# SiLU of tile 2 ahead of the first GELUs, a split product, and two last roots in one

**Profile.** How to read it: one execution, slowest core, us unless ns; L and a number is a source line. 1 busy time by engine, 2 the same in 40 slices (tenths; PEclk the granted TensorE clock), 3 DMA queues, 4 the chain that set the end, 5 groups by cost and what they waited for, 6 DMA issues and landing times.

```text
span 105.2 us, 2119 instructions; the slowest of 8 cores (101.8 to 105.2 us)
## 1 busy us (share of the span) xinstructions
PE 81.8 (78%) x706; PEld 53.6 (51%) x706; DVE 71.6 (68%) x205; ACT 72.1 (69%) x109; POOL 53.0 (50%) x115
## 2 busy tenths in 40 slices
PE   6999999897878968888979989987879325966200
PEld 6997799776424434545425533553537123755100
DVE  1001356974799978418678895477899999999920
ACT  5001012594996799879798998559997999998240
POOL 7801155962256886069385075027440167486760
PEclk9999999999999999999999999999995885589995
DMA  1799951222852212333218400000000000000033
GB/s 55 172 109 316 395 230 50 81 76 80 254 195 75 56 53 73 104 85 92 12 14 252 142 0 0 6 0 0 3 0 0 0 0 0 0 0 0 6 103 103
DMA packets 8654, 8.39 MB, mean 80 GB/s; under 512 B 2241, under 2 KB 7362, under 8 KB 8386
## 3 DMA queue, kind: packets, MB, share of 16 engines
q1 hardware_dynamic: 8642, 8.23, 27.4%
HBM read 5.59 MB, written 0.52 MB: 58 GB/s over the span
## 4 chain that ended last, share of the span: by engine, by line
DVE 43%; PE 32%; issue 11%; ACT 5%; POOL 4%; DVEq 1%; POOLq 0%; ACTq 0%
PE score L665 6%; PE pv L765 6%; DVE w_raw L1263 5%; DVE toph L1266 5%; PE misc L778 4%; DVE hz L1255 4%; PE score L707 2%; ACT probs L528 2%; PE score L839 2%; DVE q L1112 2%; DVE q_rot L1077 2%; DVE y L1295 2%; DVE stats L1300 2%; PE misc L698 2%; DVE q_rot L1079 2%
## 5 line engine op out<-in xcount | busy, mean ns | idle before, releaser
L528 ACT ACTIVATE probs<-score 128x1024 f32<-128x1024 f32 x32 | 31.1, 1040 | 3.9 <-PE score L748 3.9
L765 PE MATMUL pv<-probs,v_cols 128*32 128x256 f32 x256 | 17.1, 385 | 3.1 <-ACT probs L528 2.2
L665 PE MATMUL score<-ones_mean 128*128 128x128 f32 x56 | 12.4, 383 | 1.0 <-DVE ones_mean L1310 1.0
L665 PEld LDWEIGHTS score<-ones_mean 128*128 128x128 f32 x56 | 11.4, 288 | 2.5 <-DVE ones_mean L1310 1.0
L765 PEld LDWEIGHTS pv<-probs,v_cols 128*32 128x32 f32 x256 | 6.9, 109 | 9.4 <-ACT probs L528 4.7
L406 POOL TENSOR_TENSOR rstd<-var,minus_half 128x1 f32<-128x1 f32 x7 | 3.9, 553 | 7.4 <-DVE var L1059 7.1
L748 PE MATMUL score<-q_stack,k_stack 32*128 32x256 f16 x128 | 6.7, 273 | 0.6 <-issue 0.6
L440 POOL TENSOR_SCALAR w_raw<-w_raw,w_inv 128x1024 f32<-128x1024 f32 x4 | 4.4, 1128 | 4.5 <-DVE w_inv L1166 4.5
L340 POOL TENSOR_TENSOR x_s<-x_s,bo_attn_s 128x256 f32<-128x256 f32 x4 | 3.1, 784 | 6.3 <-ACT bo_attn_s L602 5.3
L854 PE MATMUL score<-eye,shared 128*128 128x128 f16 x24 | 2.5, 249 | 4.6 <-DVE shared L1281 3.0
L508 ACT COPY v_cols<-score 128x128 f32<-128x128 f32 x8 | 1.8, 284 | 5.8 <-PE score L714 5.8
(11 more groups left out here) (176 smaller groups left out, 212.7 us busy)
## 6 DMA issues: line engine op xcount, KB each, us to landing
w_raw<-w1t SPq DMA_DIRECT2D x1, 1024.0 KB, 9.5
k_stack<-k_parts SPq DMA_DIRECT2D x16, 64.0 KB, 2.0
q_stack<-q_parts SPq DMA_DIRECT2D x16, 64.0 KB, 1.9
w_raw<-w2t SPq DMA_DIRECT2D x1, 1024.0 KB, 5.8
attn_w_s<-attn_w SPq DMA_DIRECT2D x2, 256.0 KB, 4.5
ln_g_s<-ln_g SPq DMA_DIRECT2D x1, 512.0 KB, 4.4
ln_b_s<-ln_b SPq DMA_DIRECT2D x1, 512.0 KB, 5.6
out<-x SPq DMA_DIRECT2D x4, 128.0 KB, 2.3
```

Source lines behind the costliest of these rows:

```text
L528: nc.scalar.activation(probs[n % RING][:, :, :], score[n % SCORE_PAIRS][:, :, :], ACT.Exp, scale=SCALE).then_inc(exped, 1)
L665: nc.tensor.matmul(bank[:, 0:P], ones_mean[:, :], ones_mean[:, :], start=True, stop=True)
L765: last = nc.tensor.matmul(pv[ROWS * i:ROWS * i + ROWS, j // 2, :], v_cols[t][:, half, QUAD * j + i, :], weights, start=(half == 0 and j % ...
```

**Old kernel.**

| What | Value |
|---|---|
| Time, median of 3 runs | 107.31 us (106.92 to 107.44) |
| Profiled execution, its own time | 106.93 us |
| Its span, slowest core (core 0) | 105.2 us |
| Spans of the eight cores | 101.8 to 105.2 us |
| Busy PE / DVE / ACT / POOL | 81.8 / 71.6 / 72.1 / 53.0 us |
| Chain that ended last: DVE / PE / issue / ACT / POOL | 43% / 32% / 11% / 5% / 4% |
| Chain from 60 us on, hidden norm on DVE (L1263, L1266, L1255) | 11.0%, 10.7%, 8.1% |
| SiLU (L555), x4 | 1117 ns each |
| Median time from issue to landing of a store of the output | 2.3 us |

**Computes.**

```python
x = _layernorm(x + attention(x))
x = _layernorm(x + cross_attention(x, ctx_2048))

h = silu(bitlinear158(x, w1, b1))          # 256 -> 1024
h = gelu(h, approximate=False)
h = layer_norm(h, ln_g, ln_b)              # over 1024
y = bitlinear158(h, w2, b2)                # 1024 -> 256
x = _layernorm(x + y)

def bitlinear158(x, w, b):
    xq = act_quant(rms_norm(x))            # 8 bits, one scale for each row
    wq = weight_quant(w)                   # -1, 0, 1 times one scale
    return einsum('bsd,od->bso', xq, wq) + b
```

**Modification.** ScalarE: `silu(2)` stands before `gelu(0)`, and `gelu(2)` before `silu(3)`. TensorE: the two halves of `up(1)` are parted, with `turn_back` of tile 3 between them. VectorE: `second_norm(2)` stands before `keep_tokens(1)`. At the end, GpSimd takes variances, roots and drifts of tiles 0 and 1 in one set of instructions of two columns, and tile 2 goes the way of tile 3: its last norm is on VectorE, not on ScalarE.

```diff
@@ store of the output (SP)
-                if t < TILES - 1:
+                if t < 2:
                     sp.wait_ge(out_made, t + 1)
                 else:
-                    sp.wait_ge(last_out_made, 1)
+                    sp.wait_ge(last_out_made, t - 1)
@@ GpSimd, in third_power(t)
-                power(t, var3_made, var3, rstd3, rstd3_made)
-            def drift(t):
-                pool.wait_ge(rstd3_made, t + 1)
-                nc.gpsimd.tensor_scalar(drift3[:, t:t + 1], mv3[:, t, 0:1], rstd3[:, t:t + 1], -1.0, ALU.mult,
-                                        ALU.mult).then_inc(drift3_made, 1)
+                pool.wait_ge(var3_made, 2)
+                nc.gpsimd.tensor_tensor(rstd3[:, t:t + 1], var3[:, t:t + 1], minus_half[:, :], ALU.pow).then_inc(rstd3_made, 1)
+            def first_two_thirds():
+                pool.wait_ge(mv3_made, 2)
+                nc.gpsimd.tensor_scalar(var3[:, 0:2], mv3[:, 0:2, 1], 1.0, EPS, ALU.mult, ALU.add).then_inc(var3_made, 1)
+                nc.gpsimd.tensor_scalar(drift3[:, 0:2], mv3[:, 0:2, 0], -1.0, 0.0, ALU.mult, ALU.add).then_inc(mean3_turned, 1)
+                pool.wait_ge(var3_made, 1)
+                nc.gpsimd.tensor_tensor(rstd3[:, 0:2], var3[:, 0:2], minus_half[:, :].to_broadcast([P, 2]),
+                                        ALU.pow).then_inc(rstd3_made, 1)
+                pool.wait_ge(mean3_turned, 1)
+                pool.wait_ge(rstd3_made, 1)
+                nc.gpsimd.tensor_tensor(drift3[:, 0:2], drift3[:, 0:2], rstd3[:, 0:2], ALU.mult).then_inc(drift3_made, 1)
@@ GpSimd, order
-            for t in range(TILES - 1):
-                third_power(t)
-                drift(t)
+            first_two_thirds()
+            third_power(2)
@@ ScalarE, order
             silu(0)
             keep_rows(TILES - 1)
             silu(1)
+            silu(2)
             gelu(0)
             gelu(1)
             sum_deviations(0)
             sum_deviations(1)
-            silu(2)
+            gelu(2)
             silu(3)
-            gelu(2)
             gelu(3)
...
-            for t in range(TILES - 1):
+            for t in range(2):
                 third_norm(t)
@@ TensorE, order (up(t) is now prepare_up(t), up_half(t, 0), up_half(t, 1))
             turn_o(last)
-            up(1)
+            prepare_up(1)
+            up_half(1, 0)
             turn_back(last)
+            up_half(1, 1)
             project_out(last)
@@ VectorE, order
             second_sum(2)
+            second_norm(2)
             keep_tokens(1)
             last = TILES - 1
             scale_o(last)
-            second_norm(2)
             second_sum(last)
             keep_tokens(2)
             second_norm(last)
...
+            third_norm(2)
             third_norm(last)
```

More of the change, by code:

```diff
@@ L184, in build @@
         const_made, v_zeroed, eye16_made = sem("const_made"), sem("v_zeroed"), sem("eye16_made")
-        ones_made = sem("ones_made")
+        ones_made, mean3_turned = sem("ones_made"), sem("mean3_turned")
         abs_summed, step_made, w_round, w_held, w_quant = (
@@ L568, in third_norm @@
             def third_norm(t):
-                act.wait_ge(drift3_made, t + 1)
+                act.wait_ge(drift3_made, 1)
                 nc.scalar.activation(finished[t][:, :], y3[t][:, :], ACT.Identity, bias=drift3[:, t:t + 1],
@@ L825, in up, with prepare_up @@
             def up(t):
-                pair = score[(2, 0, 1, 2)[t]]
+                prepare_up(t)
+                up_half(t, 0)
+                up_half(t, 1)
+            def prepare_up(t):
                 after(pe, xq_t_kept, t + 1)
@@ L834, in up, with up_half @@
                     pe.wait_ge(silu_made, 1)
[L835 to L841, removed]
+            def up_half(t, half):
+                pair = score[(2, 0, 1, 2)[t]]
+                columns = slice(512 * half, 512 * half + 512)
+                nc.tensor.matmul(pair[:, half, :], u_t[t][:, :], b1_rows[:, columns], start=True, stop=False)
+                for m in range(2):
+                    last = nc.tensor.matmul(pair[:, half, :], xq_t[t][:, m, :], w1q[:, m, columns], start=False,
+                                            stop=(m == 1))
+                if half == 1:
+                    last.then_inc(up_made, 1)
             def turn_hidden(t):
@@ L1304, in third_norm @@
             def third_norm(t):
-                dve.wait_ge(rstd3_made, t + 1)
+                dve.wait_ge(rstd3_made, t)
                 nc.vector.tensor_scalar(finished[t][:, :], y3[t][:, :], mv3[:, t, 0:1], rstd3[:, t:t + 1], ALU.subtract,
```

**Estimate beforehand.** From 76 us to the end VectorE's gapless hidden-layer work was taken to bound the kernel, so the first centring's start and the final root's wait count. 107.31 + 2.9 - 0.95 = 109.3 us, slower, within 108.3 to 110.0.

**After the run.** The edit cost 3.3% of the run time.

The changed kernel is slower: 110.42 us, median of 7 runs (110.07 to 110.90), against 107.31 us before (7 runs, 106.72 to 107.97). The ratio is 1.0333, with a 95% interval of 1.0300 to 1.0366.

A forecast was written before the change was run, and what follows sets the result against it.

The forecast's parts named there:

- The main cause: ScalarE: SiLU of tile 2, waiting for products ending at 74.69 us, holds back GELU of tile 0, which ends at 78.2.
- the stretch from the last norm to the end: Stores behind the last norm: the prediction gave no term for them.
- the wait for the first root: First root behind VectorE's first centring: raises the delay from 2.8 us to about 2.9.
- The first centring: VectorE's centring of tile 0 on the hidden layer: starts near 78.85 us, 2.8 us later.
- The tail: GpSimd's last root starts near 100.37 us, not 101.33, with tiles 0 and 1 done together: 0.95 us won.
- The strongest way to the other side: Tile 2's products end by 71.3 us, only the tail counts: 106.4 us; chance of faster 0.08.

**Why the prediction was right in its direction and too small in its size.**

**The main cause.** SiLU of tile 2 ahead of the first GELU makes ScalarE wait for products that come too late: SiLU of tile 1 ended at 70.60 us (69.49 + 1.11), the products of tile 2 at 73.94 (73.34 + 0.60). So ScalarE stands idle for 3.37 us, the first GELU starts at 76.41 us and not at 72.22, and VectorE, the engine that sets the end from here on, idles 2.65 us where it had no gap. With ScalarE's old order put back in the changed kernel the time was 106.82 us beside 107.24 before; with the new order alone in the kernel before it was 111.58 beside 107.14. The prediction named this cause and the direction, and both held. The time was forecast as 109.3 us, at most 110.0, and came out at 110.42. Two steps failed: the stretch from the last norm to the end, which the sum left out, and the wait for the first root, which was taken far too small. Four terms make the difference, counted from VectorE's sum of tile 2, which lies ahead of all that was changed; the first three on core 0, the stores as medians of the eight cores.

- *The first centring, forecast 2.8 us later.* It starts 2.39 us later (13.20 to 15.59). The forecast took it that the split product of tile 1 and the earlier norm of tile 2 would cancel. They did not: the sum of tile 3 came 0.36 us sooner (7.79 to 7.43), because turning the attention output back no longer stood behind the second half of that product (it began 5.70 us after the sum of tile 2, 68.20 - 62.50, and not 6.21, 69.10 - 62.89), while the earlier norm of tile 2 delayed VectorE's step ahead of it by only 0.09 us (5.10 to 5.19). The products of tile 2 came 0.36 us sooner with it, where the forecast had them no earlier. The term was too large by 0.4.
- *The first root behind it, forecast as 0.1 us more.* This step failed: it cost 0.84 (the hidden norm of tile 0 moved by 3.23, the centring by 2.39). GpSimd's variance of 128 values fell beside VectorE's second centring and took 1.20 us in place of 0.21. With the centring of tile 1 moved out of the way it took 0.19 us, and the norm started 1.01 us sooner. The forecast carried over a duration from a stretch where VectorE had only small instructions, though the trace of before already had the next variance stretched to 0.47 us beside a centring. The Trainium skill (SBUF — State Buffer, section Who interferes with whom) says that a VectorE instruction with two SBUF inputs contends with a GpSimd one that reads SBUF, over shared ports that are held as an exclusive lock; this trace agrees, as the 1.20 us end 0.06 us after the centring.
- *The tail, forecast to win 0.95 us.* Up to the last norm it did: 1.23 us from the last variance to the end of that norm, where it was 2.18.
- *The stores, not in the sum at all.* This step failed too, and more plainly: the forecast let the end of the kernel move with the last norm. Before, the span ended 2.90 us behind the last norm, and now 3.74 us behind it, so 0.84 of the 0.95 is given back. With the old tail put back in the changed kernel the last norm ended 0.94 us later, the span ended 0.60 us sooner behind it, and the time was 110.58 us, the same within its interval. What kept its length in the traces is the stretch from the issue of the second of the four stores to the end, a median of 4.45 us before and 4.54 now: that store landed a median of 3.05 us after its issue before and 3.24 now, and the others behind it. Before, it was issued 1.57 us ahead of the end of the last norm, and now 0.74 us ahead. Counted from the sum of tile 2 its issue moved by 3.13 us on core 0 (37.87 to 41.00), as far as the end of the kernel; with the old tail put back it is issued at 41.11, so the joined root of the first two tiles brought it only 0.1 us. No run moved that store alone, so this is read from traces and not tested.

Sum: 2.39 + 0.84 - 0.95 + 0.84 = 3.1 us, as measured, where 2.9 - 0.95 = 1.95 had been forecast. The strongest way to the other side, that an earlier quantised tile 2 would be multiplied so early that GELU of tile 0 is not held back, did not occur: counted from the sum of tile 2, the last of its products began at 10.84 us and not at 11.20, just the 0.36 by which the sum of tile 3 came sooner. Of the two moves in ScalarE's order only the early SiLU costs: with GELU of tile 2 alone put back behind SiLU of tile 3, every stage on core 0 stayed within 0.01 us. The time of that kernel, 109.76 us with a spread from 108.63 to 110.97, does not settle this by itself.

What stays open is why the second store takes about 3 us to land, where the first took a median of 1.81 us before, and with it how much the closer issues of the four stores add. Before, the first and the last were issued 2.9 to 3.4 us apart, now 1.3 to 1.4 us on five cores and 2.4 to 2.8 on the three others, where a stretched issue held up the last one. Issuing the last store from ScalarE shortened its issue to 0.37 us and did not bring the end forward, so it isn't the issuing list. On core 4 of the changed kernel the DMA engines stand almost idle for three slices of 0.25 us ahead of the last store, so there at least it isn't the bandwidth of the transfers either.

**What to carry to other kernels.**

An instruction moved ahead in an engine's list holds up all behind it until its own input has come: before moving it, compare when that input ends with when the instruction that it overtakes could have started, and carry the difference to the engine that sets the end. A shorter chain ahead of the last stores is worth only what the stores let through, so read the time from the last computed value to the end of the span as a stage of its own, and look in it for the store that the end follows, which need not be the last one issued. And a short GpSimd instruction that took 0.2 us at one place can take 1.2 at another, where VectorE runs a long one with two inputs beside it: before moving work, look at what will stand beside it.

**What the runs showed of the hardware that was not expected.**

GpSimd's variance of 128 values took 0.19 to 0.22 us beside an idle or lightly used VectorE, in the kernel before and the changed one, and up to 1.20 us beside a `scalar_tensor_tensor` of 128x1024. On all eight cores every GpSimd mean, mean square or variance of 128 values that began under such an instruction ended 0.05 to 0.16 us after it (23 before, 32 in the changed kernel). One that began together with it kept 0.19 us (both at 81.73 us in the changed kernel). Beside VectorE's reduction, which reads one input, GpSimd's work on 128 values kept its 0.19 us (at 83.41 us in the changed kernel, while the reduction ran from 83.05 to 84.27).

Four stores of 128 KB issued within 1.4 us landed a median 3.1 us after issue on core 4, where four issued over 2.9 us had taken 1.9; on core 2, issued as close together, they took 1.9. The second of the four stores landed a median of 3.05 us after its issue over the eight cores of the kernel before and 3.24 of the changed one, and the stretch from its issue to the end of the span had a median between 4.45 and 4.84 us in all eight kernels, whether the four were issued close together or not.
